# Another order of the first stage in a fused attention kernel, and the context's values by column halves

**Profile.** The page is one execution under the profiler, slowest core; times in us unless marked ns, Lnnn a source line. Parts: engine busy times, 40 slices in busy tenths (PEclk is TensorE's granted clock), DMA queues, the critical chain, the costliest instruction groups (busy, mean ns, idle before and its releaser), DMA issues.

```text
span 191.2 us, 3405 instructions; the slowest of 8 cores (187.3 to 191.2 us)
## 1 busy us (share of the span) xinstructions
PE 166.4 (87%) x1014; PEld 142.8 (75%) x1014; DVE 140.1 (73%) x535; ACT 109.6 (57%) x327; POOL 52.4 (27%) x87
## 2 busy tenths in 40 slices
PE   4849499899889959999999999987999999987961
PEld 4716378578769958999999998975888867686850
DVE  5487947717988787858889789888866748576871
ACT  3143785776778937777877997533444545442110
POOL 3772620707343376107062000042002002000500
PEclk9966969999999996999999999999999999997697
DMA  3999999990008498000000000000000000000001
GB/s 94 250 331 331 328 289 164 161 309 32 3 25 257 83 397 307 30 2 3 0 2 0 3 0 2 3 0 2 0 0 3 0 0 2 3 0 0 2 0 55
DMA packets 6038, 16.61 MB, mean 87 GB/s; under 512 B 1724, under 2 KB 3588, under 8 KB 5380
## 3 DMA queue, kind: packets, MB, share of 16 engines
q0 software_dynamic: 1872, 8.39, 17.1%
q1 hardware_dynamic: 4004, 7.98, 12.9%
q10 hardware_dynamic: 144, 0.03, 0.1%
HBM read 18.23 MB, written 0.26 MB: 97 GB/s over the span
## 4 chain that ended last, share of the span: by engine, by line
PE 56%; DVE 18%; ACT 8%; DMA 5%; POOL 5%; issue 3%; SPq 0%; DVEq 0%; ACTq 0%; POOLq 0%
PE ps L834 7%; PE ps L702 7%; PE ps L1732 6%; DMA a_w_kx<-in_w_kx 5%; PE ps L807 5%; PE ps L1750 4%; PE ps L793 4%; DVE a_q_stats L518 4%; POOL a_q_rstd L238 4%; PE ps L847 3%; PE ps L836 3%; PE ps L824 3%; PE ps L711 2%; PE ps L808 2%; ACT a_q_raw L346 1%
## 5 line engine op out<-in xcount | busy, mean ns | idle before, releaser
L238 POOL TENSOR_TENSOR a_q_rstd<-a_q_var,minus_half 128x8 f32<-128x8 f32 x8 | 13.7, 1718 | 44.2 <-DVE a_q_var L522 44.2
L377 ACT ACTIVATE a_p<-ps,a_top 128x256 f32<-128x256 f32 x32 | 15.4, 480 | 11.6 <-DVE a_top L604 11.6
L807 PE MATMUL ps<-kT,a_qT 128*128 128x256 f32 x64 | 20.1, 395 | 0.4 <-ACT a_px L379 0.4
L702 PE MATMUL ps<-w_q,xs_q 128*128 128x256 f32 x128 | 18.4, 299 | 1.1 <-ACT a_q_raw L346 1.1
L702 PEld LDWEIGHTS ps<-w_q,xs_q 128*128 128x128 f32 x128 | 16.7, 200 | 3.5 <-issue 2.2
L1732 PE MATMUL ps<-late_up,work_zT 128*128 128x256 f32 x72 | 18.7, 382 | 0.0
L834 PE MATMUL ps<-a_pT,v 128*128 128x256 f32 x64 | 17.7, 401 | 0.2 <-ACT a_y L392 0.2
L603 DVE TENSOR_REDUCE a_top<-ps 128x1 f32<-128x256 f32 x32 | 13.4, 419 | 5.7 <-PE ps L808 5.1
L1124 POOL TENSOR_TENSOR late_rstd<-late_mv,minus_half 128x1 f32<-128x1 f32 x4 | 2.3, 574 | 53.2 <-DVE late_mv L1381 53.2
L57 PE MATMUL ps<-ident 128*128 128x128 f32 x74 | 14.2, 368 | 2.6 <-POOL ident L256 2.6
L392 ACT ACTIVATE a_y<-ps,a_inv_smooth 128x256 bf16<-128x256 f32 x32 | 13.7, 492 | 4.1 <-PE ps L836 4.1
(11 more groups left out here) (246 smaller groups left out, 413.5 us busy)
## 6 DMA issues: line engine op xcount, KB each, us to landing
w_q<-in_w_q POOLq DMA_DIRECT2D x8, 512.0 KB, 16.8
late_up<-in_up SPq DMA_DIRECT2D x1, 2304.0 KB, 12.2
a_w_out<-in_w_out POOLq DMA_DIRECT2D x1, 2048.0 KB, 30.3
late_down<-in_down SPq DMA_DIRECT2D x1, 1152.0 KB, 13.8
a_w_k<-in_w_k POOLq DMA_DIRECT2D x2, 512.0 KB, 9.9
a_w_kx<-in_w_kx SPq DMA_DIRECT2D x1, 1024.0 KB, 10.4
a_w_v<-in_w_v POOLq DMA_DIRECT2D x2, 512.0 KB, 11.4
a_w_vx<-in_w_vx SPq DMA_DIRECT2D x1, 1024.0 KB, 10.1
```

What stands on the lines that cost most here:

```text
L238: nc.gpsimd.tensor_tensor(q_rstd[:, s].rearrange("p t j -> p (t j)"), q_var[:, s].rearrange("p t j -> p (t j)"), minus_half[:, 0:4 * TT], ...
L377: nc.scalar.activation(p[:, s, t], ps[:, 2 + t, 0:S], ACT.Exp, bias=top[:, s, t, 0:1], accum_out=total[:, s, t, 0:1])
L702: last = nc.tensor.matmul(out, part[:, kt, rows], w[:, kt], start=kt + n == 0, stop=kt + n == KT)
L807: nc.tensor.matmul(ps[:, 2 + t, 0:S], qT[:, g % 2, 0, t, h], kT[:, g, :], start=True, stop=True)
```

**Timings so far.**

| | us |
|---|---|
| median of 3 runs (192.33 to 192.84) | 192.64 |
| the profiled execution's own time | 192.94 |
| its span, on the slowest core (core 4) | 191.2 |
| PE busy | 166.4 (87%) |
| DVE busy | 140.1 (73%) |
| ACT busy | 109.6 (57%) |
| POOL busy | 52.4 (27%) |

**Computes.**

```python
ln_out = _ln(hidden_states, ln_w, ln_b)
q = _fp8_linear_pertensor(ln_out, wq, wq_scale, q_in_scale).reshape(b, s, g, hpg, d)
q = _ln(q, qln_w, qln_b)
k = _fp8_linear_pertensor(ln_out, wk, wk_scale, k_in_scale).reshape(b, s, g, d)
k = _ln(k, kln_w, kln_b)
v = _fp8_linear_pertensor(ln_out, wv, wv_scale, v_in_scale).reshape(b, s, g, d)
core = _gqa(q, k, v).reshape(b, s, nh * d)
qx = _fp8_linear_pertensor(ln_out, wqx, wqx_scale, qx_in_scale).reshape(b, s, g, hpg, d)
qx = _ln(qx, qxln_w, qxln_b)
kvx = jnp.einsum('bsi,oi->bso', cond, w_kv_x)
kx, vx = jnp.split(kvx, 2, axis=-1)
kx = _ln(kx.reshape(b, sc, g, d), kxln_w, kxln_b)
vx = vx.reshape(b, sc, g, d)
xout = _gqa(qx, kx, vx).reshape(b, s, nh * d)
```

**Change tried.** Ahead of the heads, every engine's order is another:

- GpSimd issues the first queries' weights first, and the keys' and all others once the first scaled input is there; the loads of turn 5 and later, and of the output, are issued behind the reciprocal roots of turn 0 and of the keys. Turn 1's roots are taken in two halves.
- VectorE makes all four splits ahead of any statistics of products; ScalarE makes three of the four high parts, where it made two.
- TensorE makes the first queries, then the context's keys, then the first context queries; the first values stand behind the keys, one half ahead of and one behind the context's transposes. Ten products that only keep it busy follow the first transposes, and six fewer precede them.
- The context's values are made in one bank by column halves of 64 columns, as the context's keys were; before, each product filled both halves of a bank, and there were two banks. Copying out the context's keys, and one half of its values, is VectorE's.
- Turn 2 is made and measured in the first step of the loop over heads, where it was ahead of it.

```diff
     TURNS = (0, 1, 2, 3, KEYS, 4, 5, 6, 7)
-    MADE_AT = (-1, -1, -1, 1, 5, 6, 9, 13, 17)
+    MADE_AT = (-1, -1, 0, 1, 5, 6, 9, 13, 17)
     TURNED_AT = (-1, -1, 3, 7, 10, 12, 15, 19, 23)
-    STATISTICS_AT = (-1, -1, -1, 1, 3, 4, 5, 7, 9)
+    STATISTICS_AT = (-1, -1, 0, 1, 3, 4, 5, 7, 9)
     NORM_AT = (-1, -1, 0, 2, 4, 5, 6, 8, 10)
...
     PCT = 128
-    K_BANKS, CK_BANK, V_BANKS, CV_BANKS = (2, 3), 4, (6, 7), (5, 4)
+    K_BANKS, CK_BANK, V_BANKS, CV_BANK = (2, 3), 4, (6, 7), 5
     IN_ORDER = (Q, QX, K, V)
...
         tick(nc.gpsimd.memset(ident[:], 0.0))
-        keys_in(0)
+        queries_in(0)
         settle()
...
         power(x_var[:], rstd[:], x_var_ready, 1, x_rstd_ready)
-        queries_in(0)
+        pool.wait_ge(y_in_ready, 1)
+        keys_in(0)
         values_in(0)
-        keys_in(1)
         queries_in(1)
...
         queries_in(2)
+        keys_in(1)
         queries_in(3)
+        power(kx_var[:], kx_rstd[:], kx_var_ready, 1, kx_rstd_ready)
+        for t in range(TT):
+            turn_power(0, t)
+        for t in range(TT):
+            power(k_var[:, t], k_rstd[:, t], k_var_ready, t + 1, k_rstd_ready)
         queries_in(4)
...
         queries_in(7)
-        power(kx_var[:], kx_rstd[:], kx_var_ready, 1, kx_rstd_ready)
         for t in range(TT):
-            turn_power(0, t)
-        for t in range(TT):
-            power(k_var[:, t], k_rstd[:, t], k_var_ready, t + 1, k_rstd_ready)
-        for m in (1, 2):
-            turn_powers(m)
-            turn_normalised(m)
+            turn_power(1, t)
+        turn_normalised(1)
         for n in range(LAST):
...
-        def context_keys_out():
-            act.wait_ge(kxT_done, 1)
-            nc.scalar.activation(kxT[:].rearrange("p (c j) s -> p j c s", c=2),
-                                 ps[:, CK_BANK].rearrange("p (j c s) -> p j c s", j=GH, c=2), ACT.Identity,
-                                 scale=vec[:, 6:7], bias=vec[:, 7:8]).then_inc(kxT_ready, 1)
         def context_values_out(c):
-            act.wait_ge(vx_done, c + 1)
-            for t in range(TT):
-                keys = slice(t * SC, (t + 1) * SC)
-                last = nc.scalar.activation(vx[keys, t, c * CHUNK:(c + 1) * CHUNK], ps[keys, CV_BANKS[c]], ACT.Copy)
+            act.wait_ge(vx_done, 1)
+            for t in range(TT):
+                last = nc.scalar.activation(vx[t * SC:(t + 1) * SC, t, c * CHUNK:(c + 1) * CHUNK],
+                                            ps[c * SC:(c + 1) * SC, CV_BANK], ACT.Copy)
             last.then_inc(vx_ready, 1)
...
             input_scaled(kind)
+        input_scaled(V)
         act.wait_ge(scales_ready, 1)
-        input_high(K)
-        input_scaled(V)
+        for kind in (QX, K, V):
+            input_high(kind)
         context_normalised()
-        input_high(V)
         first_queries_normalised()
-        context_keys_out()
+        keys_normalised()
         turn_out(0)
-        keys_normalised()
         keys_out()
...
         turn_out(1)
-        context_values_out(1)
-        turn_raw(2)
         for n in range(LAST):
...
             high, low = parts(kind)
-            if kind in (K, V):
-                dve.wait_ge(xs_hi_ready, 1 if kind == K else 2)
+            if kind != Q:
+                dve.wait_ge(xs_hi_ready, IN_ORDER.index(kind))
             for kt in range(KT):
...
                                            op0=ALU.mult, op1=ALU.mult).then_inc(kx_shift_ready, 1)
+        def context_keys_out():
+            dve.wait_ge(kxT_done, 1)
+            nc.vector.tensor_scalar(kxT[:].rearrange("p (c j) s -> p j c s", c=2),
+                                    ps[:, CK_BANK].rearrange("p (j c s) -> p j c s", j=GH, c=2), vec[:, 6:7],
+                                    vec[:, 7:8], ALU.mult, ALU.add).then_inc(kxT_ready, 1)
+        def context_values_out(c):
+            dve.wait_ge(vx_done, 1)
+            dve.wait_ge(vx_ready, c)
+            for t in range(TT):
+                last = nc.vector.tensor_copy(vx[t * SC:(t + 1) * SC, t, c * CHUNK:(c + 1) * CHUNK],
+                                             ps[c * SC:(c + 1) * SC, CV_BANK])
+            last.then_inc(vx_ready, 1)
...
         dve.wait_ge(scales_ready, 1)
-        for kind in (Q, QX):
-            input_rounded(kind)
-            input_high(kind)
-            input_low(kind)
+        input_rounded(Q)
+        input_high(Q)
+        input_low(Q)
+        input_rounded(QX)
         input_rounded(K)
+        input_low(QX)
+        input_rounded(V)
+        input_low(K)
+        input_low(V)
         context_statistics()
-        input_low(K)
-        input_rounded(V)
         for t in range(TT):
...
         context_shifts()
+        key_statistics(0)
         turn_shifts(0)
-        key_statistics(0)
+        key_statistics(1)
         turn_normalised(0)
-        key_statistics(1)
-        input_low(V)
         key_shifts()
         keys_normalised()
+        context_keys_out()
         keys_out()
...
         values_out(1)
-        for t in range(TT):
-            turn_statistics(2, t)
+        context_values_out(1)
         for n in range(LAST):
...
                 tops(n + 1)
-            if n == 0:
-                turn_shifts(2)
             for i in placed(WEIGHTED_AT, n - ROUNDED_LATER):
...
             pe.wait_ge(consts_ready, 2)
-            keep_busy(nc, ps[:, 0], ident, 14)
+            keep_busy(nc, ps[:, 0], ident, 8)
             for t in range(TT):
...
             last.then_inc(zT_done, 1)
+            keep_busy(nc, ps[:, 0], ident, 10)
...
-        def context_values(c):
+        def context_values():
             pe.wait_ge(w_vx_in, 16)
-            if c:
-                pe.wait_ge(kxT_ready, 1)
             for kt in range(KT):
-                last = nc.tensor.matmul(ps[:, CV_BANKS[c]], ctxT[:, kt].rearrange("p a s -> p (a s)"),
-                                        w_vx[:, kt, c * CHUNK:(c + 1) * CHUNK], start=kt == 0, stop=kt == KT - 1)
+                for c in range(2):
+                    last = nc.tensor.matmul(ps[c * SC:(c + 1) * SC, CV_BANK], ctxT[:, kt, 0],
+                                            w_vx[:, kt, c * CHUNK:(c + 1) * CHUNK], start=kt == 0, stop=kt == KT - 1)
             last.then_inc(vx_done, 1)
...
-        def values(half):
+        def values(half, t):
             pe.wait_ge(w_v_in[half], 16)
...
-                pe.wait_ge(v0_ready, 1)
-                pe.wait_ge(v1_ready, 1)
+                pe.wait_ge((v0_ready, v1_ready)[t], 1)
             else:
                 pe.wait_ge(y_in_ready, 4)
-            for t in range(TT):
-                linear(ps[:, V_BANKS[t]], *parts(V), t, w_v[:, half], v_done)
+            linear(ps[:, V_BANKS[t]], *parts(V), t, w_v[:, half], v_done)
...
             pe.wait_ge(w_q_in[g], 16)
-            for kind, t in ((0, 0), (0, 1), (1, 0), (1, 1)) if m == 0 else ((0, 0), (1, 0), (0, 1), (1, 1)):
-                cols = slice(kind * 2 * HD, (kind + 1) * 2 * HD)
-                pe.wait_ge(xs_ready, 1 + kind)
-                linear(ps_q[:, t, cols], *parts((Q, QX)[kind]), t, w_q[:, g, :, cols], q_done if kind else None)
+            for t in range(TT):
+                for kind in range(2):
+                    cols = slice(kind * 2 * HD, (kind + 1) * 2 * HD)
+                    linear(ps_q[:, t, cols], *parts((Q, QX)[kind]), t, w_q[:, g, :, cols], q_done if kind else None)
+        def first_turn_made(kind):
+            pe.wait_ge(w_q_in[0], 16)
+            pe.wait_ge(xs_ready, 1 + kind)
+            cols = slice(kind * 2 * HD, (kind + 1) * 2 * HD)
+            for t in range(TT):
+                linear(ps_q[:, t, cols], *parts((Q, QX)[kind]), t, w_q[:, 0, :, cols], q_done if kind else None)
...
         rows_transposed()
+        first_turn_made(0)
         context_keys()
-        turn_made(0)
+        first_turn_made(1)
         keys()
+        values(0, 0)
         context_keys_transposed()
+        values(0, 1)
         turn_transposed(0)
-        values(0)
         keys_transposed()
...
         scores(0)
-        context_values(0)
-        values(1)
+        context_values()
+        for t in range(TT):
+            values(1, t)
         turn_transposed(1)
-        context_values(1)
-        turn_made(2)
         for n in range(LAST):
...
-    early_free.extend(((v_done, 4), (vx_done, 2), (kT_done, 2), (q_done, TT * (TURNS.index(KEYS) + 1))))
+    early_free.extend(((v_done, 4), (vx_done, 1), (kT_done, 2), (q_done, TT * (TURNS.index(KEYS) + 1))))
     heads_free.append((y_ready, NH))
```

**Forecast.** The prediction took a chain across engines, not one engine's busy time, to bound the start. Its terms 2.3 + 0.6 + about 0.2 = 3.1 us, less 0.4 for new waits, gave 2.7 us: 189.9 us, range 188.4 to 191.8.

**Outcome.** The kernel now needs 2.3% less time.

The changed kernel took 188.06 us (median of 4 runs, 187.92 to 188.25) where the kernel before took 192.74 us in the same session: ratio 0.9765, 95% interval 0.9744 to 0.9786. That is 4.7 us less; the forecast was 2.7 us less, and 188.06 us lies under its range.

What follows compares the result with a forecast made beforehand.

Steps and rivals of the forecast that it cites:

- the start is a chain across the engines: Ahead of the first scores: splits, statistics, roots, normalisation and transposes bound the start, not one engine's busy time.
- but VectorE then sets the pace: At the start, with TensorE's gap filled: first turn's statistics end near 20.2 us as before, key statistics near 22.3, was 23.7.
- a gain of 2.3 us by the first scores: Keys' transposes start near 26.3 us instead of 28.58, so the first scores come about 2.3 us earlier.
- ScalarE's new order: Ahead of the keys' transposes: ScalarE normalises the keys before it empties the first turn; no size of its own.
- The clock: TensorE at 0.50 over 12 to 16 us: filling its gap should about halve the context's keys, 3.68 us before.
- The second turn's reciprocal roots by halves: After the first scores: roots taken by halves instead of one 1.64 us call after both statistics, about 0.6 us gained.
- the shorter values: Ahead of the second scores: column halves take away the second half of the context's values (1.88 us), about 0.2 us gained.
- The third turn (turn 2) behind the second scores: Its 2.48 us of products move behind the scores but must still be made, so the chain keeps only some 3 us.
- The feared way to the other side: Third turn made later delays turns for heads 4 and on; 2.48 us returns as a wait: 193.4 us; chance of slower 0.06.
- the 0.4 us taken off for new waits: Subtracted from the summed gain for late issue of the later loads and for ScalarE's order: 0.4 us.

**Why the prediction was right on the direction and wrong on the size.**

- **Direction: right.** The prediction said that the start is a chain across the engines, and that what is gained in it carries through the heads, where TensorE is nearly always busy. So it is: the first scores start 3.87 us earlier on core 4, and its span ends 4.9 us earlier.
- **The failed step: "but VectorE then sets the pace", with a gain of 2.3 us by the first scores and nothing for the clock.** The prediction said that the context's keys would take half the time once ten products and the first queries fill TensorE's gap. It then took from the trace of before that VectorE ends the first turn's statistics near 20.2 us, "as before". That time was in part made by TensorE: VectorE had waited 0.78 us for the context's keys, at half the clock, and 0.18 us for the first queries. In the changed kernel both waits are gone and the input is there 0.56 us earlier; on core 4 these statistics end at 19.1 us and those of the keys at 21.0 us, where 22.3 was forecast. The transposes of the keys come 4.42 us earlier and the first scores 3.87 us, instead of 2.3.
- **The largest cause that a run shows, and the main one of the difference from the forecast, is where the products stand that only keep TensorE busy.** With 14 of them ahead of the input's transposes and none behind, as in the kernel before (changed: 8 ahead, 10 behind), and all else as changed, the kernel takes 190.0 us (ratio 0.9860, interval 0.9837 to 0.9882, against 0.9765 and 0.9744 to 0.9786): 2.7 us less than before, and 1.8 us more than the changed kernel. That the 190.0 us lie beside the forecast of 189.9 us is luck in part, as other terms of the forecast were off too (below).
- **The other cause of the gain that a run shows is the order of the queues ahead of the keys' transposes, in several engines at once.** It is about as large. With the value split, the copy of the context's keys, the first turn's copy out and the first values back where they stood in ScalarE's, VectorE's and TensorE's queues, all together, the changed kernel takes 189.8 us, 1.6 us more (ratio 0.9850, interval 0.9813 to 0.9887). ScalarE's share of the value split (0.91 us), the copy of the context's keys (0.80 us) and the first turn's copy out (1.63 us) had stood ahead of the keys' normalisation, which started 1.78 us after its inputs were there. In TensorE's queue the first values had stood ahead of the keys' transposes, 3.33 us at a clock of 0.50, and ended 0.6 us after ScalarE was done. With this order undone about 1.0 us is lost by the first scores on the one core whose first values stayed fast, and up to 1.8 us more on the others. The prediction named ScalarE's new order, but from the key statistics (1.4 us earlier) to the transposes (2.3 us earlier) it left 0.9 us for all that stands between; measured on core 4 it was 1.6 us (2.8 and 4.4 us earlier).
- **ScalarE's order is needed, but its cost when undone alone is no share of the gain.** Undone alone, with all else as changed, it costs 2.9 us (191.1 us, ratio 0.9916, interval 0.9884 to 0.9949), where the order of all three engines undone costs 1.6. ScalarE's old order meets TensorE's new order there, TensorE idles 2.27 us, and the clock falls to 0.50 behind it. It shows that TensorE's new order cannot do without ScalarE's.
- **The clock: right in mechanism, and left out of the sum.** It was forecast that the context's keys take half, and on core 4 they do (3.68 to 1.94 us; on core 1 of the changed kernel they still took 3.45 us, and VectorE waited 0.69 us for them). With the old placement of the keep-busy products the first queries and the context's keys were both slow on four cores of eight (2.05 and 3.68 us), and these took 1.1 us more from the first scaled input to the first scores. The chip's time is that of its slowest core, so it is enough that one of eight is hit. The Trainium skill, page "TensorE: Matmul & The Clock Gate", section "What's actually happening", names two states, 1.2 GHz as the default and 2.4 GHz under activity; the 0.50 and 1.00 of the traces, and 3.68 against 1.94 us for the same products, agree with it.
- **The six products taken from ahead of the input's transposes: missed.** On core 4 the input's rows were normalised by 7.34 us before, and their transposes waited behind the products until 8.20 us; now they start at 7.12 us, and the first scaled input is there 0.56 us earlier. The prediction had no term for it. Without the ten products behind but with eight ahead the kernel is 1.2 us slower than changed, with 14 ahead and none behind 1.8 us; the difference between these two is inside their intervals.
- **The parts depend on each other.** Moving the products alone in the kernel before brought 0.8 us (ratio 0.9956), not 1.8. The old order gives the rest back: TensorE idles for half of 16 to 22 us, the clock falls, and the first values, up to 3.76 us at the lower clock, hold the keys' transposes. From the changed kernel's side the products (1.8 us) and the order of the three engines (1.6 us) make 3.4 us; the ratio 0.9765 stands for 4.5 us. The remaining 1.1 us (the new order of the weight loads, the first queries ahead of the context's keys, the roots by halves, the column halves) was not run apart.
- **The second turn's reciprocal roots by halves, forecast at 0.6 us, and 0.2 us for the shorter values: near.** From the first scores to the second turn's transposes it was 5.98 us on core 4 and is 5.17 us, 0.8 us less. This was read from the trace and not run alone.
- **The third turn (turn 2) behind the second scores, forecast to bring no more: right.** The second scores start 8.4 us earlier, turn 3's products only 4.84 us. With turn 2 put back ahead of the loop the kernel takes the same time (ratio 0.9779 against 0.9765). The feared way to the other side, a third turn made too late, did not occur, and the 0.4 us taken off for new waits do not show: the 4.68 us at the second turn's transposes are 4.9 us at the end of the span.
- **Column halves:** the context's values take 1.94 us where two products of all 128 columns took 1.94 and 1.88 us. The Trainium skill, page "TensorEngine Tiling (Array Packing)", section "Theoretical Speedup", gives up to 2 times for a dimension of 64 or less; here it was 3.82 to 1.94 us. What it was worth in the time was not run alone.

**What to carry to other kernels.**

When work is taken from several engines' queues at the start, ask of each instruction of the chain whether its releaser or its own queue started it: a row with no idle time ahead of it, though its inputs were ready for over a microsecond, names the engine whose order has to change. Look at every engine that meets there: here both ScalarE's and TensorE's queues held the keys' transposes, and with TensorE's order new and ScalarE's old the kernel took 191.1 us, with both old 189.8 us. Before you take a time of the old trace over as "as before", ask what it waited for, and whether the change removes that wait. Where TensorE idles for some microseconds early on, compare the same groups of products across the cores, those in its queue ahead of the next meeting point above all: the time is the slowest core's, so a clock that falls on some cores counts in full. Work moved ahead of a wait is only worth what is left at the next meeting point; read the gain there and not at the instruction that moved.

**What the runs showed of the hardware.**

- After the same idle stretch (3.57 us, in one execution) some cores went on at a clock of 0.50 and others at 1.00.
- The clock of the profile can read 1.00 while products run at half speed. Without the ten products behind the transposes, core 2 shows the first line below for its stretch, and still took 3.68 us for the context's keys, as a core at 0.50 does, and not 1.94 us.

```profile
12.00:16.00 4.00, 3.77 (x14) 2.34 (x16) 3.24 (x11) 3.13 (x8) 2.00 (x4) 1.00 0.90 253
```

```profile
14.21 3.68 PE L719 MATMUL ps<-a_w_kx,ctxT 128*64 128x512 f32 x8
```

Early in a kernel the duration of a known group of products is the safer measure of the clock.
